# Edge features and destinations of a chunk in one load, and a seventh instead of an eighth of the halves with a tile fetched row by row, in a graph layer on one core

## The chip, the core and the metric

The kernel runs on one core of one Trainium2 chip. The time is device microseconds for one execution; what is compared is the median of several. Before the change it is 1943.45 us (three runs, 1941.76 to 1945.05).

## What is computed

One layer of a graph network with 6250 nodes of 128 features and 200,000 edges of 64 features, the edges sorted by destination. Cut to what matters:

```python
h = jnp.maximum(_layernorm(x), 0.0)
msg_in = jnp.concatenate([h[src], h[dst], e], axis=-1)       # 128 + 128 + 64
messages = jax.nn.silu(msg_in @ w1 + b1) @ w2 + b2
messages = messages * jax.nn.sigmoid(msg_in @ wg + bg)
agg = jax.ops.segment_sum(messages, dst, num_segments=n) / jnp.maximum(deg, 1.0)[:, None]
return x + jax.nn.silu(jnp.concatenate([h, agg], axis=-1) @ wu + bu)
```

## The kernel before, in words

**Tables.** The products of h with the node parts of w1 and wg are made once a node and stored in DRAM: src_table and dst_table, one row of 256 numbers (1 KB) a node. An edge then needs one row of each and its own product with the edge part of the weights.

**Chunks and halves.** The edges go in 196 chunks (CHUNKS) of 8 tiles of 128 edges; a chunk has two halves of 4 tiles, 391 halves in all, numbered p. The buffers of the edges (lhs, dst_row, rhs, hot, count) exist twice and alternate by chunk; those of a half (zp, sig, act_T, msg, mp) alternate by half.

**Destinations.** Since the edges are sorted, the destinations of a chunk lie in a window of 64 nodes (WINDOW). The chunk's operand lhs has 128 partitions: the lower 64 hold the transposed edge features, the upper 64 a one-hot matrix of the destinations within the window. rhs holds the edge weights below and the window's 64 rows of dst_table above, so one product adds both parts. The one-hot rows come about in place: SyncE loads the 1024 destinations of the chunk, repeated on 64 partitions, into the upper half of lhs (dst_row, line 906), and VectorE compares them with the partition's node (hot_rows, line 1084). A second form of the one-hot matrix (hot_cols, line 1091) serves to add the messages up.

**Source rows.** GpSimd gathers the rows of src_table for one tile at a time, 128 rows by an indirect DMA (line 978), into a ring of RING = 7 chunks; before it opens a ring place it waits for the sigmoids of the half that used it (line 984). In 48 halves (DIRECTS), the second half of every fourth chunk from chunk 7 on, the last tile isn't gathered. Its 128 rows are fetched one by one into direct[0] or direct[1] by SyncE (64 rows) and ScalarE (64 rows), each row by a DMA of its own of 1 KB (fetch_rows, line 889). The addresses stand in SBUF, and each queue reads 16 at a time into registers (places, line 879). SyncE spreads its 64 rows over 4 chunks, 16 behind each chunk's loads; ScalarE issues 8 behind each half's sigmoid.

**Order of the work.** Each engine has its own unrolled program in a fixed order; semaphores join them. For a chunk c SyncE waits until TensorE has finished the products of chunk c-2, whose buffers the loads overwrite (line 915, z_done), and then issues the load of the destinations (906), of the edge features (908) and of the window (911), and then its rows. TensorE's order around a half is: products of act_T with w2 for half p (1280), then for half p+2 the gates' products with lhs (1250), the gathered rows transposed in (1262), the product that ends z (1264), then the messages of half p are added up (1294). Before the first half of a chunk TensorE waits for lhs_in, which counts the edge features' and the window's DMA, and for hotT_done of hot_rows (lines 1247 and 1248). VectorE runs hot_rows of chunk c+1 behind a_mul of chunk c's first half; hot_rows waits for dst_in, which counts the destinations' DMA alone (line 1083).

**Other loads.** Once every eight chunks SyncE stores a pair of tiles of dst_table (869), once every sixteen it reads x back (853) and stores a group of output (860).

Of the kernel before, what the change touches and what calls it, by code (L numbers as in the profile page):

```python
# [15 lines left out]
SPAN = 4  # L16
DIRECTS = CHUNKS // SPAN - 1
ENGINE_ROWS = P // 2
# [59 lines left out]
def direct_chunk(j):  # L78

    return SPAN * j + 2 * SPAN - 1  # L80
# [77 lines left out]
def gnn_program(nc, x, src_cols, src_direct, dst_rows, dst_cols, dst_first, e_ch, w_z, w_sq, biases, out):  # L158
# [10 lines left out]
    e_rows = e_ch.rearrange("c f n -> (c f) n")  # L169

    ctx = ExitStack()
    with ctx:
# [548 lines left out]
        lhs_in = [sem(f"lhs_in{k}") for k in range(2)]  # L721
        dst_in = [sem(f"dst_in{k}") for k in range(2)]
# [160 lines left out]
        def fetch_rows(eng, kind, row0, j, rows, at):  # L883


            if rows.start == 0 and j >= 2:
                eng.wait_ge(sig_done, 2 * direct_chunk(j - 2) + 2)
            for r in range(row0 + rows.start, row0 + rows.stop):
                eng.dma_start(direct[j % 2][r:r + 1, :].bitcast(u8), src_bytes[ds(at[r % 16], ROW_BYTES)].unsqueeze(0)) \  # L889
                    .then_inc(direct_in[j % 8], 16)  # L890
                if r % 16 == 15:
                    last = r + 1 == row0 + ENGINE_ROWS
                    places(kind, j + 1 if last else j, row0 if last else r + 1, at)
# [7 lines left out]
        with nc.Block() as block:  # L901

            @block.sync
            def _(sp):
                def load_edges(c, k):
                    sp.dma_start(dst_row[k], dst_rows[ds(c, 1), :].to_broadcast([WINDOW, CHUNK])) \  # L906
                        .then_inc(dst_in[k], 16)
                    sp.dma_start(lhs[k][0:ED, :], e_rows[ds(c * ED, ED), :]).then_inc(lhs_in[k], 16)  # L908

                def load_window(base, k):  # L910
                    sp.dma_start(rhs[k][WINDOW:P, :], dst_table[ds(base, WINDOW), :]).then_inc(lhs_in[k], 16)  # L911

                def windowed():
# [7 lines left out]
                    for c in range(2, CHUNKS):  # L921
# [17 lines left out]
                def general():  # L939
                    store_dst(sp, range(DST_EARLY, QUADS))  # L940
                    all_dst_stored(sp)
                    for k in range(2):
                        sp.wait_ge(dst_in[k], 16)
                        sp.wait_ge(lhs_in[k], 32)
                    with sp.Fori(0, CHUNKS) as c:
                        sp.wait_ge(g_start, TILES * c + 1)
                        sp.sem_inc(read_up, 1)
                        sp.dma_start(g_idx, src_cols[:, ds(c * TILES, TILES)]).then_inc(g_in, 16)
                        sp.dma_start(gdst[:, :], dst_cols[:, ds(c * TILES, TILES)]).then_inc(g_in, 16)
                        sp.dma_start(lhs[0][0:ED, :], e_rows[ds(c * ED, ED), :]).then_inc(g_in, 16)  # L950
# [73 lines left out]
            def _(act):  # L1024
                def windowed():
# [9 lines left out]
                    def some_rows(p):  # L1035
                        j, rows = p // (2 * SPAN), direct_share(p % (2 * SPAN), 2 * SPAN)
                        if j < DIRECTS:
                            fetch_rows(act, mybir.EngineType.Activation, ENGINE_ROWS, j, rows, at)
# [3 lines left out]
                    places(mybir.EngineType.Activation, 0, ENGINE_ROWS, at)  # L1042
# [192 lines left out]
            def _(pe):  # L1235
                def windowed():
                    def z_products(p):
# [8 lines left out]
                        if p % 2 == 0:  # L1246
                            pe.wait_ge(lhs_in[k], 32 * (c // 2 + 1))
# [148 lines left out]
```

## Time and profile before

| | before |
|---|---|
| median of 3 runs | 1943.45 us |
| the profiled execution, its own time | 1940.28 us |
| its span, first to last instruction | 1938.5 us |
| mean granted TensorE clock | 0.985 |
| TensorE matmul busy | 1807.1 us, 93% |
| VectorE / ScalarE / GpSimd busy | 70% / 24% / 74% |
| gathers from src_table | 837 into gath + 646 into xs = 1483 |
| rows issued one by one | 3072 by SyncE, 3072 by ScalarE |
| DMA moved | 346.68 MB, 179 GB/s |

The span is that of the one profiled execution; sums are made against it. GpSimd's busy time counts a gather's 0.95 us and not the gap behind it. SyncE has no arithmetic and no busy time: its work is seen in its queue's instructions (SPq), and how long it waited in a view of its own. A row of a timeline merges like instructions that follow one another: "x16" are sixteen, and the time is from the first one's start to the last one's end.

### The profile page before, as it was taken

The numbers are of one execution on the slowest core, as the hardware profiler recorded it, in microseconds if no ns is written. First come the engines' busy times: TensorE is split into PE (matmuls) and PEld (weight loads), VectorE is DVE, ScalarE is ACT, GpSimd is POOL, SyncE is SP. The second block draws the span as 40 slices with busy tenths as digits, with TensorE's granted clock in tenths as the row PEclk, the third lists the DMA queues.
The fourth block names the chain that finished last, engine by engine and source line by source line (L and its number), as shares of the span: only waits on it lengthen the run. The fifth ranks groups of instructions, "written<-read, shape, count | busy, mean of one in ns | idle before, by whom it ended". The sixth has DMA issues, their size and how long they took to land.

```text
span 1938.5 us, 48339 instructions
## 1 busy us (share of the span) xinstructions
PE 1807.1 (93%) x13119; PEld 1566.8 (81%) x13119; DVE 1353.6 (70%) x2537; ACT 469.0 (24%) x520; POOL 1442.5 (74%) x1529
## 2 busy tenths in 40 slices
PE   7799999999989999999999989999999999998997
PEld 6588878778778887888888778888777888887886
DVE  7567767667657776777667666777766776775776
ACT  5422222222222222222222222222222222221222
POOL 7677777777777777777777777777777777777773
PEclk9899999999999999999999999999999999999999
DMA  9566667776667776777776767767766777776774
GB/s 314 146 173 179 176 176 186 176 180 173 170 172 177 183 183 169 186 183 176 181 177 175 182 170 177 185 171 190 185 170 169 184 182 177 185 182 164 179 186 106
DMA packets 165960, 346.68 MB, mean 179 GB/s; under 512 B 41366, under 2 KB 92244, under 8 KB 165684
## 3 DMA queue, kind: packets, MB, share of 16 engines
q0 software_dynamic: 72208, 196.57, 40.1%
q1 hardware_dynamic: 86004, 143.02, 28.8%
q10 hardware_dynamic: 7472, 3.94, 1.0%
q8 instruction: 107, 1.75, 0.4%
q14 instruction: 169, 1.38, 0.3%
HBM read 327.38 MB, written 16.00 MB: 177 GB/s over the span
## 4 chain that ended last, share of the span: by engine, by line
PE 36%; SPq 26%; DMA 21%; issue 7%; DVE 4%; POOL 2%; ACT 2%; ACTq 1%; DVEq 0%; POOLq 0%
DMA rhs<-dst_table 20%; SPq L889 14%; PE zp L1250 8%; PE zp L1264 7%; PE mp L1280 6%; PE sum_p L1294 6%; SPq L879 4%; PE zp L1262 4%; SPq L908 3%; SPq L906 2%; SPq L911 2%; PE mp L621 2%; ACT sig L1033 1%; POOL xs L978 1%; POOL gath L978 1%
## 5 line engine op out<-in xcount | busy, mean ns | idle before, releaser
L978 POOL DMA_INDIRECT gath<-src_table,idx x837 | 794.3, 949 | 255.5 <-issue 250.6
L978 POOL DMA_INDIRECT xs<-src_table,idx x646 | 614.3, 951 | 205.4 <-issue 191.8
L1033 ACT ACTIVATE sig<-zp 128x1024 f32<-128x1024 f32 x391 | 400.7, 1025 | 1397.6 <-DVE zp L1110 829.0
L1294 PEld LDWEIGHTS sum_p<-hot,msgs 128*128 128x128 f32 x3126 | 411.8, 193 | 189.2 <-issue 177.9
L1250 PE MATMUL zp<-rhs,lhs 128*128 128x128 f32 x3126 | 425.1, 279 | 92.2 <-DMA rhs<-dst_table 84.9
L1131 DVE TENSOR_TENSOR msgs<-mp,sig 128x512 f32<-128x512 f32 x391 | 269.5, 689 | 294.2 <-PE mp L1280 285.5
L1250 PEld LDWEIGHTS zp<-rhs,lhs 128*128 128x128 f32 x3126 | 384.6, 193 | 109.5 <-DMA rhs<-dst_table 107.5
L1280 PEld LDWEIGHTS mp<-w_square,aT 128*128 128x128 f32 x3126 | 410.6, 192 | 10.6 <-issue 0.6
L1280 PE MATMUL mp<-w_square,aT 128*128 128x128 f32 x3126 | 411.9, 275 | 0.0
L1264 PE MATMUL zp<-lhs,rhs 128*128 128x512 f32 (+1 forms) x782 | 405.8, 601 | 0.0
L1294 PE MATMUL sum_p<-hot,msgs 128*128 128x64 f32 x3126 | 396.2, 270 | 3.4 <-DVE msgs L1131 3.4
L1084 DVE TENSOR_SCALAR_CACHE_REDUCE lhs<-lhs,own_node 64x1024 f32<-64x1024 uint16 x196 | 250.6, 1279 | 141.0 <-DMA lhs<-in_dst_rows 135.7
L1123 DVE TENSOR_TENSOR aT<-zp,sig 128x512 f32<-128x512 f32 x391 | 268.9, 688 | 92.7 <-ACT sig L1033 88.0
L621 PE MATMUL mp<-b_parts,ones_bf 128*128 128x512 bf16 x404 | 153.1, 379 | 6.3 <-DVE dcol L590 4.2
L1110 DVE TENSOR_TENSOR zp<-zp,gath 128x512 f32<-128x512 f32 x216 | 147.5, 683 | 8.3 <-PE zp L1250 1.7
L1091 DVE TENSOR_TENSOR hot<-fixed,drel 128x512 f32<-128x512 f32 x196 | 133.5, 681 | 0.0
L1262 PE MATMUL zp<-ident,gath 128*128 128x128 f32 x837 | 128.6, 276 | 0.1
L1264 PEld LDWEIGHTS zp<-lhs,rhs 128*128 128x128 f32 x782 | 120.2, 194 | 0.0
L1110 DVE TENSOR_TENSOR zp<-zp,xs 128x512 f32<-128x512 f32 (+1 forms) x167 | 113.9, 682 | 6.7 <-PE zp L1250 1.7
L1262 PEld LDWEIGHTS zp<-ident,gath 128*128 128x128 f32 x837 | 100.3, 143 | 0.3 <-DMA gath<-src_table,idx 0.3
L1262 PE MATMUL zp<-ident,xs 128*128 128x128 f32 x646 | 99.1, 275 | 0.0
L1262 PEld LDWEIGHTS zp<-ident,xs 128*128 128x128 f32 x646 | 77.2, 143 | 0.1
(114 smaller groups left out, 771.4 us busy)
## 6 DMA issues: line engine op xcount, KB each, us to landing
lhs<-in_dst_rows SPq DMA_DIRECT2D x196, 256.0 KB
lhs<-in_e_ch SPq DMA_DIRECT2D x196, 256.0 KB
direct<-src_table ACTq DMA_DIRECT2D x3072, 1.0 KB
direct<-src_table SPq DMA_DIRECT2D x3072, 1.0 KB
gath<-src_table,idx POOLq DMA_INDIRECT x837
rhs<-dst_table SPq DMA_DIRECT2D x196, 64.0 KB
xs<-src_table,idx POOLq DMA_INDIRECT x646
src_table<-sums SPq DMA_DIRECT2D x12, 512.0 KB
```

Source lines behind the costliest of these rows:

```text
L889: eng.dma_start(direct[j % 2][r:r + 1, :].bitcast(u8), src_bytes[ds(at[r % 16], ROW_BYTES)].unsqueeze(0)) \
L978: return pool.indirect_dma_start(out=to, out_offset=None, in_=table[:, :], in_offset=bass.IndirectOffsetOnAxis(ap=index, axis=0))
L1033: nc.scalar.activation(flat(sig[p % 2]), zp[p % 2][:, :], ACT.Sigmoid).then_inc(sig_done, 1)
L1084: nc.vector.tensor_scalar(lhs[k][WINDOW:P, :], dst_row[k].bitcast(u16)[:, 0::2], own_node[WINDOW:P, c:c + 1], None, ALU.is_equal, ALU.add, ...
L1110: last = nc.vector.tensor_tensor(z[:, 0:n, :], z[:, 0:n, :], gath[c % RING][:, tiles[0]:tiles[0] + n, D:2 * D], ALU.add)
L1123: nc.vector.tensor_tensor(act_T[b][:, 0:w], zp[b][:, 0:w], flat(sig[b])[:, 0:w], ALU.mult) \
L1131: nc.vector.tensor_tensor(flat(msg[b])[:, 0:w], mp[b][:, 0:w], flat(sig[b])[:, HALF * P:HALF * P + w], ALU.mult).then_inc(msg_done, 1)
L1250: last = nc.tensor.matmul(z[:, HALF * P + i * D:HALF * P + (i + 1) * D], lhs[k][:, t * P:(t + 1) * P], rhs[k][:, D:2 * D], start=(i == 0 a ...
L1262: nc.tensor.matmul(z[:, i * P:(i + 1) * P], rows, ident[:, :], start=(i == 0), stop=False, is_transpose=True, skip_group_check=True)
L1264: nc.tensor.matmul(z[:, 0:n * P], rhs[k][:, 0:D], lhs[k][:, tiles[0] * P:(tiles[-1] + 1) * P], start=False, stop=True, skip_group_check=Tr ...
L1280: last = nc.tensor.matmul(mp[b][:, i * D:(i + 1) * D], act_T[b][:, i * P:(i + 1) * P], w2_sb, start=False, stop=True, skip_group_check=True)
L1294: last = nc.tensor.matmul(sp_[:, 0:WINDOW], msg[b][:, i, :], hot[c % 2][:, t, :], start=(p % 2 == 0 and i == 0), stop=True, skip_group_che ...
```

## The change

The host lays the edge features and 64 copies of the chunk's destinations (as 32-bit integers, seen as floats) behind one another in one array of 196 x 128 x 1024 numbers. SyncE loads a chunk of it by one DMA into all 128 partitions of lhs. Its semaphore edges_in is what hot_rows and TensorE now wait for; the window has one of its own, window_in. The value that marks repeated edges in the last chunk becomes 65535 instead of -1; VectorE reads the lower 16 bits of each number, in which the two are the same.

A tile is fetched by single rows in the second half of a chunk after every 7 halves instead of 8: 54 tiles instead of 48. Each engine still takes 64 rows of a tile, now spread over 7 steps of a half (9 or 10 rows) on ScalarE and over two such steps for each chunk (18 or 19 rows) on SyncE.

```diff
-SPAN = 4
-DIRECTS = CHUNKS // SPAN - 1
-ENGINE_ROWS = P // 2
+STEPS = 7
+DIRECTS = (2 * CHUNKS - 2 * STEPS) // STEPS
+SP_ROWS, ACT_ROWS = 64, 64
...
 def direct_chunk(j):
-    return SPAN * j + 2 * SPAN - 1
+    return (STEPS * (j + 2) - 2) // 2
...
-def direct_share(step, steps):
-    return range(ENGINE_ROWS * step // steps, ENGINE_ROWS * (step + 1) // steps)
+def direct_share(share, step, steps):
+    return range(share * step // steps, share * (step + 1) // steps)
...
                 def load_edges(c, k):
-                    sp.dma_start(dst_row[k], dst_rows[ds(c, 1), :].to_broadcast([WINDOW, CHUNK])) \
-                        .then_inc(dst_in[k], 16)
-                    sp.dma_start(lhs[k][0:ED, :], e_rows[ds(c * ED, ED), :]).then_inc(lhs_in[k], 16)
+                    sp.dma_start(lhs[k][:, :], e_rows[ds(c * P, P), :]).then_inc(edges_in[k], 16)
 
                 def load_window(base, k):
-                    sp.dma_start(rhs[k][WINDOW:P, :], dst_table[ds(base, WINDOW), :]).then_inc(lhs_in[k], 16)
+                    sp.dma_start(rhs[k][WINDOW:P, :], dst_table[ds(base, WINDOW), :]).then_inc(window_in[k], 16)
...
-                        j, step = (c + 2) // SPAN - 1, (c + 2) % SPAN
-                        if 0 <= j < DIRECTS:
-                            fetch_rows(sp, mybir.EngineType.SP, 0, j, direct_share(step, SPAN), at)
+                        for j, step in (divmod(2 * c - 4, STEPS), divmod(2 * c - 3, STEPS)):
+                            if j < DIRECTS:
+                                fetch_rows(sp, mybir.EngineType.SP, 0, SP_ROWS, j, direct_share(SP_ROWS, step, STEPS), at)
...
                     def some_rows(p):
-                        j, rows = p // (2 * SPAN), direct_share(p % (2 * SPAN), 2 * SPAN)
+                        j, rows = p // STEPS, direct_share(ACT_ROWS, p % STEPS, STEPS)
...
                     def hot_rows(c):
                         k = c % 2
-                        dve.wait_ge(dst_in[k], 16 * (c // 2 + 1))
+                        dve.wait_ge(edges_in[k], 16 * (c // 2 + 1))
...
                         if p % 2 == 0:
-                            pe.wait_ge(lhs_in[k], 32 * (c // 2 + 1))
+                            pe.wait_ge(edges_in[k], 16 * (c // 2 + 1))
+                            pe.wait_ge(window_in[k], 16 * (c // 2 + 1))
                             pe.wait_ge(hotT_done, c + 1)
...
+    dst_copies = np.broadcast_to(dst_rows[:, None, :], (CHUNKS, WINDOW, CHUNK)).astype(np.int32)
...
-        "e_ch": e.transpose(0, 2, 1),
+        "e_dst": np.concatenate([np.ascontiguousarray(e.transpose(0, 2, 1)).view(np.int32), dst_copies], axis=1).view(np.float32),
```

On SyncE, two chunks of the edge loop before, around a store of dst_table (TENSOR_LOAD direct_at is places, the ISA row the window's base):

```order
L906 DMA lhs<-in_dst_rows 64x1024 [waits z_done,pair_stored]
L908 DMA lhs<-in_e_ch 64x1024
L911 ISA
L911 DMA rhs<-dst_table 64x256
L889 DMA direct<-src_table 1x1024 x16
L879 TENSOR_LOAD direct_at
L869 DMA dst_table<-dcol 128x2x256 [waits pair_staged]
L906 DMA lhs<-in_dst_rows 64x1024 [waits z_done]
L908 DMA lhs<-in_e_ch 64x1024
L911 ISA
L911 DMA rhs<-dst_table 64x256
L889 DMA direct<-src_table 1x1024 x16
```

The same place now:

```order
L906 DMA lhs<-in_e_dst 128x1024 [waits z_done,pair_stored]
L909 ISA
L909 DMA rhs<-dst_table 64x256
L889 DMA direct<-src_table 1x1024 x5
L879 TENSOR_LOAD direct_at
L889 DMA direct<-src_table 1x1024 x13
L869 DMA dst_table<-dcol 128x2x256 [waits pair_staged]
L906 DMA lhs<-in_e_dst 128x1024 [waits z_done]
L909 ISA
L909 DMA rhs<-dst_table 64x256
```

A chunk has one load fewer, 18 rows here instead of 16, and the addresses are read between the rows instead of always behind them.

On ScalarE, three halves of the loop before:

```order
L1033 ACTIVATE sig<-zp 128x1024
L889 DMA direct<-src_table 1x1024 x8
L1033 ACTIVATE sig<-zp 128x1024
L889 DMA direct<-src_table 1x1024 x8
L879 TENSOR_LOAD direct_at
L1033 ACTIVATE sig<-zp 128x1024
```

and now:

```order
L1031 ACTIVATE sig<-zp 128x1024
L889 DMA direct<-src_table 1x1024 x10
L879 TENSOR_LOAD direct_at
L1031 ACTIVATE sig<-zp 128x1024
L889 DMA direct<-src_table 1x1024 x9
L1031 ACTIVATE sig<-zp 128x1024
```

Behind a sigmoid stand 9 or 10 rows instead of 8, and the reading of addresses comes 4 times in 7 halves instead of 4 in 8.

## Rows read from the trace of the kernel before

**Rows 1.** The page: busy us, share of the span and instructions of each engine.

```profile
PE 1807.1 (93%) x13119; PEld 1566.8 (81%) x13119; DVE 1353.6 (70%) x2537; ACT 469.0 (24%) x520; POOL 1442.5 (74%) x1529
```

**Rows 2.** Timeline of GpSimd (start us, us, engine line op, [idle before]): gathers from src_table.

```profile
52.83 0.95 POOL L978 DMA_INDIRECT xs<-src_table,idx  x1 [8.43 <-DMA src_table<-sums]
...
1912.95 0.94 POOL L978 DMA_INDIRECT xs<-src_table,idx  x1 [0.30 <-issue]
```

**Rows 3.** The page: the chain that ended last, shares of the span.

```profile
PE 36%; SPq 26%; DMA 21%; issue 7%; DVE 4%; POOL 2%; ACT 2%; ACTq 1%; DVEq 0%; POOLq 0%
DMA rhs<-dst_table 20%; SPq L889 14%; PE zp L1250 8%; PE zp L1264 7%; PE mp L1280 6%; PE sum_p L1294 6%; SPq L879 4%; PE zp L1262 4%; SPq L908 3%; SPq L906 2%; SPq L911 2%; PE mp L621 2%; ACT sig L1033 1%; POOL xs L978 1%; POOL gath L978 1%
```

**Rows 4.** Timeline of SyncE's queue, quiet stretch: a chunk's program, and the eighth load.

```profile
1245.17 0.49 SPq L906 DMA_DIRECT2D lhs<-in_dst_rows  x1
1245.71 0.60 SPq L908 DMA_DIRECT2D lhs<-in_e_ch  x1
1246.50 0.49 SPq L911 DMA_DIRECT2D rhs<-dst_table  x1
1247.09 5.35 SPq L889 DMA_DIRECT2D direct<-src_table  x16
...
1306.90 0.48 SPq L906 DMA_DIRECT2D lhs<-in_dst_rows  x1
```

**Rows 5.** By source line: count, ns min/median/max, first and last start; then ScalarE's timeline.

```profile
L1084 DVE TENSOR_SCALAR_CACHE_REDUCE lhs<-lhs,own_node x196: 1278/1279/1282, 61.5 to 1916.6; 64x1024 f32<-64x1024 uint16 x196
L1084 DVE DVE_READ_ACCUMULATOR lhs<-lhs,own_node x196: 81/82/85, 62.8 to 1917.8; 64x1 f32 x196
...
L908 SPq DMA_DIRECT2D lhs<-in_e_ch x196: 572/590/1410, 17.1 to 1909.5; - x196
...
L879 SPq TENSOR_LOAD <-direct_at x192: 987/1266/1527, 61.2 to 1890.6; - x192
L879 ACTq TENSOR_LOAD <-direct_at x192: 1037/1352/1505, 67.5 to 1888.8; - x192
...
1263.04 2.66 ACTq L889 DMA_DIRECT2D direct<-src_table  x8
...
1273.29 5.18 SPq L889 DMA_DIRECT2D direct<-src_table  x16
...
1291.29 5.71 SPq L889 DMA_DIRECT2D direct<-src_table  x16
```

**Rows 6.** Waits of SyncE's queue: us in total, times, longest.

```profile
SPq L906 <- PE zp L1264: 142.9, 76, 12.3
...
SPq L915 <- PE zp L1264: 5.7, 4, 2.4
```

**Rows 7.** Slow stretch: the chain, SyncE's loads, and VectorE and TensorE there.

```profile
1107.13 11.59 DMA rhs<-dst_table
...
1105.81 0.49 SPq L906 DMA_DIRECT2D lhs<-in_dst_rows  x1
...
1135.83 0.49 SPq L906 DMA_DIRECT2D lhs<-in_dst_rows  x1
...
1115.78 1.28 DVE L1084 TENSOR_SCALAR_CACHE_REDUCE lhs<-lhs,own_node 64x1024 f32<-64x1024 uint16 x1 [1.44 <-DMA lhs<-in_dst_rows]
...
1118.76 1.16 PE L1250 MATMUL zp<-rhs,lhs 128*128 128x128 f32 x8 [1.39 <-DMA rhs<-dst_table]
```

**Rows 8.** Waits of all engines: us in total, times, longest.

```profile
DVE lhs L1084 <- DMA lhs<-in_dst_rows: 135.7, 117, 7.7
...
PE zp L1250 <- DMA rhs<-dst_table: 84.9, 64, 3.6
```

**Rows 9.** DMA: a queue's share, its rows, and the slow stretch (last two: DMA share, GB/s).

```profile
q10 hardware_dynamic: 7472, 3.94, 1.0%
...
L889 ACTq DMA_DIRECT2D direct<-src_table x3072: 234/235/629, 73.8 to 1897.4; - x192
...
1100.00:1180.00 80.00, 70.13 (x513) 60.28 (x511) 51.76 (x92) 16.90 (x17) 60.45 (x65) 1.00 0.68 172
```

More of the change, by code:

```diff
@@ L150, in rows_gathered, with gnn_program @@
                     if half_of(k)[0] % RING == c % RING and half_of(k)[1] == h and k <= p)
-def direct_share(step, steps):
-    return range(ENGINE_ROWS * step // steps, ENGINE_ROWS * (step + 1) // steps)
-def gnn_program(nc, x, src_cols, src_direct, dst_rows, dst_cols, dst_first, e_ch, w_z, w_sq, biases, out):
+def direct_share(share, step, steps):
+    return range(share * step // steps, share * (step + 1) // steps)
+def gnn_program(nc, x, src_cols, src_direct, dst_cols, dst_first, e_dst, w_z, w_sq, biases, out):
     fp32, bf16, i32, u16 = mybir.dt.float32, mybir.dt.bfloat16, mybir.dt.int32, mybir.dt.uint16
@@ L717, in own_to_rows @@
                 own_products(q, q % 2)
-        lhs_in = [sem(f"lhs_in{k}") for k in range(2)]
-        dst_in = [sem(f"dst_in{k}") for k in range(2)]
+        window_in = [sem(f"window_in{k}") for k in range(2)]
+        edges_in = [sem(f"edges_in{k}") for k in range(2)]
         gathered = [sem(f"gathered{j}") for j in range(2 * RING)]
@@ L881, in places, with fetch_rows @@
                     max_val=(N - 1) * ROW_BYTES, skip_runtime_bounds_check_because="indices of rows of x")
-        def fetch_rows(eng, kind, row0, j, rows, at):
+        def fetch_rows(eng, kind, row0, share, j, rows, at):
             if rows.start == 0 and j >= 2:
@@ L891, in fetch_rows @@
                 if r % 16 == 15:
-                    last = r + 1 == row0 + ENGINE_ROWS
+                    last = r + 1 == row0 + share
                     places(kind, j + 1 if last else j, row0 if last else r + 1, at)
@@ L942, in general @@
                     for k in range(2):
-                        sp.wait_ge(dst_in[k], 16)
-                        sp.wait_ge(lhs_in[k], 32)
+                        sp.wait_ge(edges_in[k], 16)
+                        sp.wait_ge(window_in[k], 16)
                     with sp.Fori(0, CHUNKS) as c:
@@ L1035, in some_rows @@
                     def some_rows(p):
-                        j, rows = p // (2 * SPAN), direct_share(p % (2 * SPAN), 2 * SPAN)
+                        j, rows = p // STEPS, direct_share(ACT_ROWS, p % STEPS, STEPS)
                         if j < DIRECTS:
-                            fetch_rows(act, mybir.EngineType.Activation, ENGINE_ROWS, j, rows, at)
+                            fetch_rows(act, mybir.EngineType.Activation, SP_ROWS, ACT_ROWS, j, rows, at)
                     act.wait_ge(direct_up, 1)
                     at = []
-                    places(mybir.EngineType.Activation, 0, ENGINE_ROWS, at)
+                    places(mybir.EngineType.Activation, 0, SP_ROWS, at)
                     for p in range(HALVES):
```

7 lines of the change are left out of this document (3 added, 4 removed).

## The prediction

> **What bounds the kernel now.** I read the engine totals first. TensorE is busy 93% of the span, so it can give little; GpSimd shows 74%, but its idle time is only the gap that stands between two gathers [rows 1]. It issues its 1483 gathers from src_table back to back, from 52.83 to 1912.95 us: 1860.1 / 1482 = 1.255 us each, and the last one starts 25.5 us before the span ends [rows 2]. So GpSimd is a bound close behind the one that ended last. A chunk costs it 7.75 gathers, 9.73 us, and the edge loop runs a little faster than that: hot_rows starts 196 times from 61.5 to 1916.6 us, 9.51 us apart [rows 5], so over the program the loop catches up with the gathers.
>
> The chain that ended last names neither. It gives 36% to TensorE, 26% to SyncE's queue and 21% to DMA, nearly all of that the transfer of a window into rhs [rows 3]. This is a ring of two chunks: TensorE finishes with the buffers of chunk c-2, SyncE issues the loads of chunk c, they land, TensorE goes on. Two stretches show two ways in which it binds.
>
> In the **quiet stretch** from 1245 to 1307 us SyncE itself is the limit. It issues the loads of eight chunks from 1245.17 to 1306.90 us, 61.73 / 7 = 8.82 us apart [rows 4]. Its own work for a chunk is 1.9 us for three DMAs, 5.2 to 5.7 us for 16 rows and 1.27 us for one load of addresses [rows 4, 5], which is 8.4 to 8.9: it hardly waits. Over the whole program it waited for TensorE ahead of a chunk's loads only 76 + 4 times in 194 [rows 6]; in the other 114 chunks its own program sets when the loads go out.
>
> In the **slow stretch** from 1105 to 1136 us the transfer is the limit. Loads go out 10.0 us apart (1105.81 to 1135.83, three steps); the window issued at 1107.13 takes 11.59 us to land and TensorE starts 0.04 us later. The destinations have landed 2.9 us before that: VectorE, which sat waiting for them, starts on them at 1115.78 [rows 7]. VectorE lost 135.7 us so in total, TensorE 84.9 in its matmul rows [rows 8].
>
> **The change, part by part.** Durations are from the one profiled execution, 1940.28 us with a span of 1938.5; the median of the runs shown, 1943.45, is 3.2 us above it.
>
> *Six tiles fewer by gather.* 6 x 1.255 = 7.5 us less on GpSimd. This is off the chain while the edge loop is no faster, so I book nothing; it is the most that the change can win, since GpSimd would then end the program.
>
> *Rows on SyncE.* 384 more rows, spread so that a chunk has 18.3 where it had 16: 2.29 more. Sixteen take 5.18 to 5.71 us, 0.324 to 0.357 each; I take 0.33, near the usual one: 0.75 us a chunk. One load of addresses for 16 rows adds 0.143 x 1.27 = 0.18 us [rows 4, 5]. As the order of instructions shows, they now stand within a chunk's rows too, which changes no sum.
>
> *One DMA fewer for a chunk.* From the start of the first load's issue to that of the second is 0.54 us, and that goes away [rows 4]. The one that is left, 128 rows of 4 KB, is priced like the dearer of the two, 0.590 us; that it could cost 0.1 more stays in the upper bound. SyncE in all: 0.75 + 0.18 - 0.54 = **+0.39 us a chunk**. Where it never waits, that is time of the program: 114 x 0.39 = +44 us. In the other 80 chunks it waited 148.6 us, 1.9 each, and 0.39 disappears in that. The bounds: all of it hidden, 0, to 114 x (0.82 + 0.22 + 0.1 - 0.54) = +68.
>
> *Destinations no longer land first.* hot_rows (1.28 + 0.08 us on VectorE [rows 5]) must follow the whole 512 KB load and come before TensorE's first gates product. In the slow stretch its end was at 1117.06, hidden 1.7 us ahead of the window. Now it starts somewhere between the old landing of the destinations (1115.78) and that of the window (1118.72). At the late end TensorE starts 1.36 us later; at the early end, with the window issued 0.54 sooner, 0.54 earlier. I take the centre, +0.41, since nothing in the trace dates the landing of the edges' half. A load closes a ring of two chunks, so half counts for each: 80 x 0.41 / 2 = +16 us, bounds -22 to +54. The Trainium skill ("DMA: Bandwidth & Descriptors", Rules for kernel authors) says that two transfers to disjoint halves of the partitions serialise over the same engines and that one of 128 partitions should be used; by that rule the merging is a plain gain, this term would be its lower bound, and no trace here has both forms.
>
> *VectorE and ScalarE.* Six halves more split z_add in two. ScalarE issues 9.14 rows in a half at 0.33 and 0.57 of a 1.35 us load of addresses, 3.8 us in all, where 8 rows took 2.66 us [rows 5]. A half lasts 4.4 us or more, so sigmoids cover it; should halves get shorter than that, ScalarE would be late next. Booked: +1.
>
> *Reuse of direct.* SyncE's last share of a tile is now issued two chunks ahead of its use instead of three. Two chunks less the 7 us of issuing leave 12 us, as much as a window needed to land in the slow stretch. I book nothing, but this is the thin spot.
>
> **Sum:** 44 + 16 + 1 = +61 us on 1940.3, so 2001; as a median, 3 more: **2004 us**.
>
> **The rivals.**
> *Faster: GpSimd ends it.* If merging shortens the ring (its lower bound) and TensorE's waits pay for SyncE's extra rows, the loop stays at 9.5 us or below, and the program ends 7.5 us earlier: 1943.5 - 7.5 = 1936. For it: SyncE has 149 us of waits against a net of 384 x 0.33 + 24 x 1.27 - 194 x 0.54 = +52 us. Against it: the waits lie in other chunks than the lateness. Chance 0.20.
> *No change.* The waits take up the 52 us, but the loop does not speed up: 1943. Chance 0.12.
> *Slower through the transfers themselves.* ACT's queue moved 7472 packets in 1.0% of 16 engines' span, 0.01 x 16 x 1938.5 = 310 us, for 3072 rows and little else, so 0.10 us for a row [rows 9]. If all rows ran on one DMA engine, 32 rows would fill it for 3.2 us of every 9.5, on top of its part of a mean share of 0.68 [rows 9]: just about full. Each added row then lengthens every chunk: 4.57 x 0.10 = 0.46 us, 194 x 0.46 = +89, so 2033. For it: landings of 11 to 12 us while the engines are on average 0.68 busy, as if a part of every load were held up. Against: nothing in the views tells engines apart. Chance 0.25. The Trainium skill ("DMA: Bandwidth & Descriptors", Why a DMA increments its semaphore by 16 and not by 1) states the mechanism: a DMA of one row from SyncE or ScalarE uses one engine, and always the lowest-numbered. The long landings agree with it, and no view shows it directly.
>
> **The numbers.** Forecast 0.43 (SyncE-bound, 2004), engine-bound 0.25, faster 0.20, no change 0.12. About 0.2%, 4 us, is what can be told from no change. So faster 0.20, same 0.12, slower 0.68. The two slower cases reach from 1965 (44 us less the ring's 22) to 2066 (68 + 54 + 1 above the median). The range must take in 1936 to leave no more than 2 in 10 out, and I cut it above at 2050: 1935 to 2050. The slower cases alone: 1965 to 2060.
>
> **What would show it.** SyncE's waits for TensorE fewer than 76 and below 143 us, and its loads in the quiet stretches 9.2 us apart; VectorE's wait for the load above 135.7 us, and TensorE's start following hot_rows instead of the window; 1477 gathers, 1.255 us apart where GpSimd does not wait; at (61 / 194) + 9.51 = 9.82 us a chunk the loop would be slower than the 7.71 gathers of a chunk, 9.68 us, so that GpSimd begins to wait for sigmoids to free its ring of seven chunks. Waits of TensorE or VectorE for direct would mean that the thin spot has given. I am wrong if SyncE still waits as long as before, or if the last gather starts within 26 us of the end and the span is under 1938.

## The result, and the profile after

The change takes 1949.5 us (median of 13 runs, 1948.34 to 1953.62), the kernel before in the same comparison 1935.46 us (13 runs). The ratio is 1.0064, 95% interval 1.005 to 1.0078: slower by 0.6%, where +3% was forecast. The profiled execution took 1948.54 us, its span is 1946.7, against 1938.5 before. Since the medians of before lie at 1935 to 1939 in these comparisons and its profiled execution took 1940.28, the two spans show about 8 of the 12 to 14 us.

The page after, first the engine totals, then the chain that ended last (by engine, by line), which answer to [rows 1, 3]:

```profile
PE 1804.0 (93%) x12924; PEld 1572.9 (81%) x13119; DVE 1359.0 (70%) x2543; ACT 467.7 (24%) x520; POOL 1433.7 (74%) x1523
...
PE 43%; SPq 19%; DMA 14%; issue 9%; ACTq 6%; DVE 5%; ACT 3%; DVEq 0%
DMA lhs<-in_e_dst 13%; SPq L889 12%; PE zp L1249 9%; PE mp L1279 9%; PE zp L1263 9%; PE sum_p L1293 7%; PE zp L1261 4%; ACTq L889 4%; SPq L879 4%; ACT sig L1031 2%; ACTq L879 2%; SPq L909 1%; PE mp L621 1%; DMA rhs<-dst_table 1%; DVE lhs L1082 1%
```

SyncE's queue has gone from 26% of the chain to 19%, and the transfer on it is now the combined load (13%) instead of the window (1%, before 20%). SyncE was not made later. Its instructions by source line (count, ns min/median/max, first and last start):

```profile
L906 SPq DMA_DIRECT2D lhs<-in_e_dst x196: 328/362/1315, 16.7 to 1917.1; - x196
...
L909 SPq DMA_DIRECT2D rhs<-dst_table x196: 474/489/1157, 55.6 to 1917.7; - x196
...
L879 SPq TENSOR_LOAD <-direct_at x216: 989/1269/1468, 61.8 to 1876.0; - x108
L879 ACTq TENSOR_LOAD <-direct_at x216: 1043/1328/1960, 68.1 to 1872.5; - x108
```

The combined DMA takes 0.362 us to issue, less than either half did (0.49 and 0.590 [rows 4, 5]); together the two halves and the window took 1.33 us from the first start to the third, now 0.55 from first to second. A stretch of SyncE's queue, for [rows 4]; the eighteen rows of 7.1 to 7.2 us hold one load of addresses each:

```profile
1251.46 0.36 SPq L906 DMA_DIRECT2D lhs<-in_e_dst  x1
1252.01 0.51 SPq L909 DMA_DIRECT2D rhs<-dst_table  x1
1252.63 7.19 SPq L889 DMA_DIRECT2D direct<-src_table  x18
1259.87 0.36 SPq L906 DMA_DIRECT2D lhs<-in_e_dst  x1
...
1268.27 0.36 SPq L906 DMA_DIRECT2D lhs<-in_e_dst  x1
```

Two chunks in a row are 8.4 us apart here, where 9.2 was foretold and 8.8 was the mean of seven before. Over the program a chunk takes 9.55 us (hot_rows starts from 62.2 to 1924.8), against 9.51 before and 9.82 foretold. The waits (us in total, times, longest), for [rows 6, 8]:

```profile
DVE lhs L1082 <- DMA lhs<-in_e_dst: 156.0, 107, 6.5
...
PE zp L1249 <- DVE lhs L1082: 68.5, 75, 5.6
...
PE zp L1249 <- DMA rhs<-dst_table: 3.9, 2, 2.2
...
DVE aT L1121 <- ACT sig L1031: 234.6, 297, 5.5
...
SPq L906 <- PE zp L1263: 131.5, 61, 11.3
```

and two of the kernel before:

```profile
DVE aT L1123 <- ACT sig L1033: 88.0, 201, 6.2
...
PE zp L1250 <- DVE lhs L1084: 6.5, 1, 6.5
```

VectorE waits 20 us more for the load, and TensorE waits for hot_rows instead of the window, as foretold, but no longer than before (68.5 + 3.9 against 84.9 + 6.5). New is VectorE's wait for the sigmoids, 234.6 us where it was 88.0. GpSimd waits for sigmoids no more than before (7.9 us in total, 9.8 before). Its last gather, the transfers by queue (packets, MB, share of 16 engines), and the first two of these queues before:

```profile
1901.40 0.94 POOL L976 DMA_INDIRECT xs<-src_table,idx  x1 [0.30 <-issue]
...
q0 software_dynamic: 71920, 195.79, 35.3%
q1 hardware_dynamic: 83644, 143.41, 23.8%
q10 hardware_dynamic: 8240, 4.34, 1.1%
...
q0 software_dynamic: 72208, 196.57, 40.1%
q1 hardware_dynamic: 86004, 143.02, 28.8%
```

The gathers end 11.5 us earlier than before (1912.95), yet the program ends 8 us later: from the last gather to the end of the span it is 45.3 us instead of 25.5. The queues of the gathers (q0) and of SyncE (q1) took 40.1% and 28.8% of the engines' time before, with nearly the same bytes; together they have dropped from 69 to 59%. What is late is seen in one of the places where the chain passes through a load, then VectorE and TensorE there:

```profile
1189.98 12.50 DMA lhs<-in_e_dst
...
1189.98 0.36 SPq L906 DMA_DIRECT2D lhs<-in_e_dst  x1
...
1202.51 1.28 DVE L1082 TENSOR_SCALAR_CACHE_REDUCE lhs<-lhs,own_node 64x1024 f32<-64x1024 uint16 x1 [4.01 <-DMA lhs<-in_e_dst]
...
1203.94 1.13 PE L1249 MATMUL zp<-rhs,lhs 128*128 128x128 f32 x8 [1.72 <-DVE lhs L1082]
```

The load needs 12.50 us, as the window did in the slow stretch of before (11.59 [rows 7]), though the engines are less busy on the mean. That is the question of the experiments.

### The profile page after: what moved, and what is told of

Read it like the earlier page. It is cut to its first block, busy times and chain, and to the rows that moved or that the text cites. A ratio compares the mean times of both kernels' runs of the same rounds, so it can differ in the third digit from the quotient of the medians.

```text
span 1946.7 us, 49532 instructions
## 1 busy us (share of the span) xinstructions
PE 1804.0 (93%) x12924; PEld 1572.9 (81%) x13119; DVE 1359.0 (70%) x2543; ACT 467.7 (24%) x520; POOL 1433.7 (74%) x1523
## 4 chain that ended last, share of the span: by engine, by line
PE 43%; SPq 19%; DMA 14%; issue 9%; ACTq 6%; DVE 5%; ACT 3%; DVEq 0%
DMA lhs<-in_e_dst 13%; SPq L889 12%; PE zp L1249 9%; PE mp L1279 9%; PE zp L1263 9%; PE sum_p L1293 7%; PE zp L1261 4%; ACTq L889 4%; SPq L879 4%; ACT sig L1031 2%; ACTq L879 2%; SPq L909 1%; PE mp L621 1%; DMA rhs<-dst_table 1%; DVE lhs L1082 1%
## 5 line engine op out<-in xcount | busy, mean ns | idle before, releaser
L976 POOL DMA_INDIRECT xs<-src_table,idx x640 | 606.2, 947 | 202.8 <-issue 193.2
L1031 ACT ACTIVATE sig<-zp 128x1024 f32<-128x1024 f32 x391 | 400.4, 1024 | 1411.2 <-DVE zp L1108 671.6
L1249 PE MATMUL zp<-rhs,lhs 128*128 128x128 f32 x3126 | 425.1, 280 | 74.1 <-DVE lhs L1082 68.5
L1121 DVE TENSOR_TENSOR aT<-zp,sig 128x512 f32<-128x512 f32 x391 | 269.7, 690 | 238.9 <-ACT sig L1031 234.6
L1082 DVE TENSOR_SCALAR_CACHE_REDUCE lhs<-lhs,own_node 64x1024 f32<-64x1024 uint16 x196 | 250.6, 1279 | 161.8 <-DMA lhs<-in_e_dst 156.0
L1108 DVE TENSOR_TENSOR zp<-zp,xs 128x512 f32<-128x512 f32 x167 | 113.1, 677 | 5.9 <-PE zp L1249 0.9
L621 PE MATMUL mp<-b_parts,ones_bf 128*128 128x512 bf16 (+2 forms) x209 | 79.2, 379 | 8.7 <-DVE dcol L590 4.4
L621 PEld LDWEIGHTS mp<-b_parts,ones_bf 128*128 128x128 bf16 x404 | 57.0, 141 | 30.2 <-DVE aT L1121 24.0
```

What stands on the lines that cost most here:

```text
L976: return pool.indirect_dma_start(out=to, out_offset=None, in_=table[:, :], in_offset=bass.IndirectOffsetOnAxis(ap=index, axis=0))
L1031: nc.scalar.activation(flat(sig[p % 2]), zp[p % 2][:, :], ACT.Sigmoid).then_inc(sig_done, 1)
L1082: nc.vector.tensor_scalar(lhs[k][WINDOW:P, :], dst_row[k].bitcast(u16)[:, 0::2], own_node[WINDOW:P, c:c + 1], None, ALU.is_equal, ALU.add, ...
L1108: last = nc.vector.tensor_tensor(z[:, 0:n, :], z[:, 0:n, :], gath[c % RING][:, tiles[0]:tiles[0] + n, D:2 * D], ALU.add)
L1121: nc.vector.tensor_tensor(act_T[b][:, 0:w], zp[b][:, 0:w], flat(sig[b])[:, 0:w], ALU.mult) \
L1249: last = nc.tensor.matmul(z[:, HALF * P + i * D:HALF * P + (i + 1) * D], lhs[k][:, t * P:(t + 1) * P], rhs[k][:, D:2 * D], start=(i == 0 a ...
```

## The experiments

Each was compared with the kernel before on the same chip; the times of before were 1937.35 (e1 to e4), 1939.42 (e5 to e8), 1939.07 (e9 to e12), 1937.62 (e13 to e16) and 1937.06 us (e17, e18). A load's semaphore rises in 16 parts, as its pieces land. From the records of the trace I took, for every load whose 16 parts can be told apart (129 to 184 of the 194), the time from issue to the 15th and to the 16th, and the mean. The table has these, the number of DMAs into direct on both queues, VectorE's wait for that load, TensorE's wait for gathers (its matmul rows), and the median:

```
                            row      15th  16th  VectorE  TensorE   median   ratio
                               DMAs   us    us   waits us waits us      us
before                         6144  4.43  8.57   135.7     0          -
change                         6912  4.39  8.68   156.0     0      1949.5   1.0064
e1  merging only               6144  4.09  4.38     0      91.2    1936.1   0.9981
e2  rows only                  6912  4.45  8.26   190.6     0      2054.8   1.0587
e3  two loads, no broadcast    6144  4.21  7.70    83.6    32.4    1936.8   0.9987
e4  80 and 48 rows             6912  4.21  4.50   488.4     0      2206.9   1.1372
e5  32 addresses, both         6912  4.33  9.14   191.0     0      1964.9   1.0126
e6  32 addresses, SyncE        6912  4.40  8.93   148.1     0      1953.4   1.0072
e7  32 addresses, ScalarE      6912  4.39  8.91   180.9     0      1956.8   1.0085
e8  merging, 32 addresses      6144  4.01  4.35     0      91.5    1933.5   0.9959
e9  even shares of ScalarE     6912  4.36  9.10   193.0     0      1955.0   1.0085
e10 ScalarE spared 16 of 64    6102  4.22  4.56    50.9    69.5    1924.7   0.9933
e11 SyncE spared 16 of 64      6102  4.09  4.40     0      75.3    1925.4   0.9933
e12 rows in four pieces        6912  4.39  8.76   163.5     0      1951.0   1.0055
e13 17 rows in one DMA         6048  4.17  4.43     0      75.7    1926.5   0.9937
e14 three DMAs of 17           6156  4.19  4.68     0      73.7    1926.6   0.9929
e15 three DMAs of 16           6210  4.20  4.64     0      69.8    1926.7   0.994
e16 50 tiles                   6400  4.24  5.30     9.9    80.2    1931.4   0.996
e17 rows of 64 bytes           6912  4.38  6.15    51.8    42.3    1929.0   0.9942
e18 50 tiles, 32 addresses     6400  4.15  4.99     3.7    84.0    1933.4   0.9971
```

(In before, e2 and e3 the load is the destinations' DMA. The DMAs of several rows in e10, e11 and e13 to e15 are counted as one each; of one row there are 6048 in e10, e11 and e15 and 5994 in e13 and e14.) Two things are to be seen. First, the 15th part is there after 4.0 to 4.5 us in every kernel; only the sixteenth differs. Second, where it is early TensorE waits for gathers: GpSimd ends the program. The exception is e4, where SyncE's program is the limit.

The one-row DMAs themselves are late together with that part. From the issue of a tile's last row to the last landing on the tile's semaphore it is, as a median over the tiles, 8.7 us in the change, 8.6 in before and 8.8 in e2, but 3.8 in e1, 3.7 in e11, 2.6 in e4, 4.3 in e16 and 5.8 in e17. No record names an engine; that the rows and one part of each load share one is what these two delays, which come and go together, say.

### The two parts alone

**e1**: the change with the 48 tiles of before. **e2**: the 54 tiles with the three loads of before (the edit stands for e1; e2 has the loads of the diff above undone).

```diff
-STEPS = 7
-DIRECTS = (2 * CHUNKS - 2 * STEPS) // STEPS
+STEPS = 8
+DIRECTS = (2 * CHUNKS - STEPS) // STEPS
```

> The one load of 512 KB a chunk, and the rows as before (48 tiles, 16 rows a chunk and 8 a half). Before and the change measured 1935.5 and 1949.5 us as medians. Theory A, ScalarE's longer row program costs the time: no loss here, 1925 to 1936 us, and VectorE's wait for sigmoids back near 88 us from 235. Theory B, VectorE's one-hot rows come late since they wait for the whole load: 1945 to 1955 us, and TensorE waits 60 us or more for hot_rows, as in the change. Theory C, the added rows load a DMA engine: no loss here, as A, but the sigmoid wait is no sign of it.

> Three loads a chunk as before, and a tile of every seventh half by rows (54 tiles, 18.3 rows a chunk). Theory A: slower than the change, since SyncE also keeps its third DMA (0.76 us a chunk more on SyncE): 1960 to 2010 us, VectorE's wait for sigmoids above 200 us. Theory B: as before, 1932 to 1940 us. Theory C: 1950 us or more, with landings of the window longer than in the kernel before and the sigmoid wait near 88 us.

Merging alone: 1936.1, 0.9981 [0.9964, 0.9997]. Rows alone: 2054.8, +5.9%. In e1 the chain that ended last is GpSimd's, and TensorE waits for its gathers:

```profile
POOL 44%; PE 29%; issue 16%; DMA 3%; DVE 3%; ACTq 2%; ACT 2%; POOLq 0%; DVEq 0%
...
PE zp L1261 <- DMA gath<-src_table,idx: 52.3, 55, 2.2
...
PE zp L1261 <- DMA xs<-src_table,idx: 38.9, 38, 1.8
...
SPq L906 <- PE zp L1263: 270.6, 164, 11.8
```

SyncE waits 297 us (270.6 and 26.4 behind the first rows) instead of 149: the 149 us that 194 x (0.54 + 0.590 - 0.362) = 194 x 0.77 gives. So the merging gives much more room than the 0.2% that the time shows; GpSimd caps it. The time is the upper end of what theories A and C foretold; B is out. In e2 the rows cost 117 us in the medians and 105 in the spans, more than theory A's range; C's open range holds it, but not the sigmoid wait that C gave (172.7 us, not near 88). The prediction's terms for rows alone, 0.75 + 0.18 us in each of 114 chunks, give 106. The number fits, the count of chunks does not: SyncE now waits ahead of 36 chunks only, so 158 are its own. Its work grows by 384 x 0.33 + 24 x 1.27 = 157 us and its waits shrink by 64, which leaves 93 of the 105. +5.9% and -0.2% make +0.6% together, since the surplus that merging makes and GpSimd hides in e1 pays for most of the rows.

**e3** takes apart what in the merging does it: 48 tiles, the host's copies of the destinations, but two DMAs of 64 partitions.

```diff
-sp.dma_start(lhs[k][:, :], e_rows[ds(c * P, P), :]).then_inc(edges_in[k], 16)
+sp.dma_start(lhs[k][WINDOW:P, :], e_rows[ds(c * P + ED, WINDOW), :]).then_inc(dst_in[k], 16)
+sp.dma_start(lhs[k][0:ED, :], e_rows[ds(c * P, ED), :]).then_inc(edges_in[k], 16)
```

> The rows as before, the destinations from the host's 64 copies, but as two DMAs with two semaphores, destinations first. Against the kernel before only the address differs that the destinations are read from. If the broadcast of one 4 KB row of DRAM is what lengthens the packets (median of a 4 KB packet of the gathers 220 ns before, 162 ns in the change), they are near 162 ns here and the time is 1925 to 1935 us; if the merging into one DMA does it, they stay near 220 ns and the time is that of before, 1935 us.

1936.8, 0.9987 [0.9969, 1.0006]. Reading 64 copies instead of one row repeatedly gives nothing; the queues of e3 (packets, MB, share) are still those of before, and behind them stand those of e1:

```profile
q0 software_dynamic: 72208, 196.57, 40.1%
q1 hardware_dynamic: 86004, 143.02, 29.5%
...
q0 software_dynamic: 72208, 196.57, 35.4%
q1 hardware_dynamic: 82868, 143.01, 23.5%
```

It is the one DMA over 128 partitions that shortens the packets, those of the gathers too: a packet of 4 KB has a median of 220 ns on the gathers' queue and 244 on SyncE's in e3, and of 159 on both in e1, worked out from all their records. The Trainium skill ("DMA: Bandwidth & Descriptors", Rules for kernel authors) says of two transfers to disjoint halves of the partitions that they serialise, and tells to "Use one 128-partition transfer". The runs agree with the advice: beyond the issue that is saved, the packets of the gathers get shorter too.

### Is it SyncE's or ScalarE's program?

**e4** gives SyncE 80 rows of a tile and ScalarE 48.

```diff
-SP_ROWS, ACT_ROWS = 64, 64
+SP_ROWS, ACT_ROWS = 80, 48
```

> The change with 80 rows of a tile on SyncE and 48 on ScalarE. Theory A: ScalarE's program is shorter by 2.3 rows a half (0.75 us), so VectorE's wait for sigmoids falls from 235 us to 120 or less; SyncE gets 4.6 rows a chunk more, 1.5 us. If ScalarE alone was the cost, 1935 to 1945 us; if SyncE was at its limit too, slower than the change, 1980 us or more, with few waits of SyncE for TensorE left. Theory C: no change, 1949 us, the rows are as many as in the change.

2206.9 us, +13.7%. SyncE waits only 39 us and is 62% of the chain: beyond its surplus, each microsecond of its program is one of the time. Its work grows by 54 x (16 x 0.33 + 1.27) = 354 us, its waits shrink by 95, and the time grows by 257. Here the 16th part lands after 4.50 us, with as many one-row DMAs in a time that is 13% longer.

**e5 to e8** read 32 addresses at a time instead of 16 (e5 on both engines, e6 SyncE, e7 ScalarE; e8 is e1 with it on both).

```diff
-direct_at[2 * j + r // 64:2 * j + r // 64 + 1, r % 64:r % 64 + 16]
+direct_at[2 * j + r // 64:2 * j + r // 64 + 1, r % 64:r % 64 + AT_ONCE[kind]]
```

> The change, but each queue reads 32 row addresses in one load instead of 16, so half of the 216 loads of 1.27 us (SyncE) and 1.33 us (ScalarE) go, if a load of 32 takes as long as one of 16. Theory S (SyncE's program is the limit of the change) and theory A (ScalarE's is) both expect a gain here; gathers would then end the program at about 1901 + 23 us after the span's start, some 1926 us. If neither is the limit (theory H: hot_rows waits for the whole load), 1946 to 1950 us as the change.

> 32 addresses a load on SyncE alone: 0.72 us a chunk less for SyncE. Theory S: most of the gain of both, 1926 to 1935 us, SyncE's waits for TensorE well above 131 us, VectorE's wait for sigmoids still near 235 us. Theory A: no gain, 1945 us or more. Theory H: as A.

> 32 addresses a load on ScalarE alone: 0.38 us a half less for ScalarE, and halves with 9 or 10 rows and a load come half as often. Theory A: 1926 to 1940 us, VectorE's wait for sigmoids falls from 235 us to below 150. Theory S: 1945 us or more, though that wait may fall too. Theory H: as S.

> One load a chunk, 48 tiles by rows as in the kernel before, and 32 addresses a load on both queues. With the merging alone the chain that ended last was GpSimd's gathers (44%), so neither S nor A is at work: 1934 to 1938 us, the same as the merging alone.

The load on SyncE and its wait in e6 (by source line, then waits):

```profile
L881 SPq TENSOR_LOAD <-direct_at x108: 1882/2188/2412, 62.5 to 1867.7; - x108
...
SPq L908 <- PE zp L1265: 170.9, 76, 11.3
```

SyncE's program is shorter by 216 x 1.27 - 108 x 2.19 = 38 us, its wait in this row longer by 39, and the time is 1953.4: nothing gained. So SyncE's program does not set the time of the change. Nor does ScalarE's, which e7 shortens by 216 x 1.33 - 108 x 2.29 = 40 us (1956.8, its interval overlaps the change's). e5, with both shortened, is slower than the change (1.0126 [1.0095, 1.0158]) and its sixteenth part later (9.14 us); no run shows why. e8 is 0.9959 [0.9935, 0.9983] and leaves nothing out; its interval overlaps that of e1.

**e9** gives ScalarE 11, 8, 11, 8, 9, 8, 9 rows behind its sigmoids, fewer where the addresses are read.

```diff
+ACT_FROM = [0, 11, 19, 30, 38, 47, 55, 64]
-j, rows = p // STEPS, direct_share(ACT_ROWS, p % STEPS, STEPS)
+j, rows = p // STEPS, range(ACT_FROM[p % STEPS], ACT_FROM[p % STEPS + 1])
```

> The change with ScalarE's 64 rows of a tile divided 11, 8, 11, 8, 9, 8, 9 over its 7 halves instead of 9, 9, 9, 9, 9, 9, 10: the halves that also read addresses (1.33 us) get 8 rows (9 in one) and last 4.0 us instead of 4.3 to 4.6, the work is the same. Theory A (ScalarE's long halves make sigmoids late): VectorE's wait for sigmoids falls from 235 us to below 180 and the time by 3 to 10 us against the change. Theory H (hot_rows waits for the whole load): no change within 2 us. Theory C (rows load one DMA engine): no change.

1955.0, ratio 1.0085 [1.0058, 1.0112]: no gain. VectorE still waits 204.9 us for sigmoids. The bunches of work on ScalarE are not it either.

**e10 and e11** leave out work: the last 16 of the 64 rows of a tile, on ScalarE or on SyncE, are replaced by one DMA of 16 fixed rows that aren't the tile's. A tile is fetched every 3.5 chunks, so this is 4.6 DMAs a chunk.

```diff
+if kind == mybir.EngineType.Activation and r - row0 >= 48:
+    if r - row0 == 48:
+        eng.dma_start(direct[j % 2][r:r + 16, :], src_table[16 * j:16 * j + 16, :]).then_inc(direct_in[j % 8], 16)
```

> The change with the last 16 of ScalarE's 64 rows of each tile replaced by one DMA of 16 rows that lie together in the table (other rows than the reference's, so the sources of those edges are left wrong): 15 row DMAs a tile fewer on ScalarE, 5 us in 7 halves. Theory A: nothing but the gathers is left, 1925 to 1932 us. Theory H: 1945 us or more. Theory C: part of the gain, since 2.1 rows a half fewer go to the engines, 1935 to 1945 us, and the same as with SyncE spared.

> The same with SyncE's last 16 rows of each tile (again other rows than the reference's): 15 row DMAs a tile fewer on SyncE, ScalarE as in the change. Theory A: at most 5 us better than the change, since 38 us less for SyncE had brought nothing. Theory H: 1945 us or more. Theory C: 1935 to 1945 us, the same as with ScalarE spared.

1924.7 and 1925.4, both 0.9933 [0.991, 0.9957 at most]. Both take 24 us off, whichever engine is spared. They are equal, as theory C said, but come out 10 us below its range. With e6 and e7, which shortened either program and gained nothing, that excludes both programs as the cause and leaves what the two share. In e11:

```profile
POOL 42%; PE 29%; issue 16%; ACTq 6%; DVE 4%; ACT 2%; DMA 2%; POOLq 0%; DVEq 0%
...
DVE aT L1125 <- ACT sig L1035: 141.3, 175, 5.6
...
1901.69 0.95 POOL L980 DMA_INDIRECT xs<-src_table,idx  x1 [0.30 <-issue]
```

The last gather starts where it does in the change (1901.69 and 1901.40), but the span ends 21.9 us behind it instead of 45.3. This is the 7.5 us of six gathers, now had: 1936.1 - 7.5 = 1928.6 by the sum, 1925 measured.

### What of the rows' DMAs is it?

**e12** was to cut each row into four pieces for four DMA engines.

```diff
-eng.dma_start(direct[j % 2][r:r + 1, :].bitcast(u8), src_bytes[ds(at[r % 16], ROW_BYTES)].unsqueeze(0))
+eng.dma_start(direct[j % 2][r:r + 1, :].bitcast(u8).rearrange("p (k b) -> p k b", k=4),
+              src_bytes[ds(at[r % 16], ROW_BYTES)].rearrange("(k b) -> k b", k=4).unsqueeze(0))
```

> The change with each row's DMA described as 4 pieces of 256 B, which should go to 4 DMA engines instead of one. Theory C: the loads land earlier, VectorE's wait for the load falls from 156 us to below 110, and the time by 5 us or more. Theories A and H: no gain; small pieces may cost as much as they bring. If the landings of a row's DMA show no more than one engine, the pieces were joined again and the run says nothing.

1951.0, the change's time; but the trace still has 3456 packets of 1024 bytes for ScalarE's rows, as many as rows, so the pieces had been joined again, and the run decides nothing.

**e13 to e15** leave SyncE's last 17 or 16 rows of a tile out, as e11, and put bytes back: one DMA of 17 rows (e13), three of 17 (e14), three of 16 (e15; two of the three go to a buffer that nothing reads).

```diff
+if kind == mybir.EngineType.SP and r >= 47:
+    if r == 47:
+        eng.dma_start(direct[j % 2][r:r + 17, :], src_table[17 * j:17 * j + 17, :]).then_inc(direct_in[j % 8], 16)
```

> The change with the last 17 of SyncE's 64 rows of each tile replaced by one DMA of 17 rows that lie together (other rows than the reference's). 17 is divided by no number up to 16 but 1, so by theory C (one DMA engine is full of rows) its 17 rows all go where single rows go, while SyncE issues as little as when it was spared with 16 rows over 16 engines (1925.4 us, load landed 4.4 us after its issue, 8.6 in the change). Theory C, by bytes: back to 1940 us or more and landings of 7 us or more. Theory C, by the number of DMAs (each row's own completion fills the engine): 1925 us and 4.4 us as there. Theory S2 (issuing on the queues is the cost): 1925 us.

> The same, with two more DMAs of 17 rows each a tile into a spare tile (nothing reads them): 34 rows more on the one engine, 9.7 a chunk, for 2 issues. Theory C, by bytes: far into the queueing, landings of 9 us or more, 1950 us or more. Theory C by number of DMAs, or S2: 1925 to 1930 us.

> The control: the same with DMAs of 16 rows, which spread over 16 engines, one each (again other rows). Same bytes and same number of issues. All theories: 1925 to 1930 us and landings near 4.5 us; if this one is slow too, it is the bytes at large and not one engine.

1926.5, 1926.6 and 1926.7. The bytes of the rows that were left out cost nothing when one DMA brings them, nor do three times as many. How many engines such a DMA used can be counted, as each engine closes its share with a packet of 4 bytes. SyncE's queue (packets, MB, share) in e13 and e15:

```profile
q1 hardware_dynamic: 82780, 143.41, 23.8%
...
q1 hardware_dynamic: 87100, 145.19, 24.5%
```

The change has 83644. In e13 17 DMAs of a tile become one and 864 = 54 x 16 packets are gone, all of 4 bytes: a DMA of 17 rows has one closing packet, so it ran on one engine, like a single row. In e15 the three DMAs of 16 rows have 16 each. So e13 and e14 did put 17 and 51 rows of a tile on one engine, as their expectations had it, and the forecast by bytes failed; which engine it was, no record names.

**e16** is complete: 50 tiles, one every seven and a half halves, so 6400 one-row DMAs and 1481 gathers.

```diff
-STEPS = 7
-DIRECTS = (2 * CHUNKS - 2 * STEPS) // STEPS
+STEPS2 = 15
+DIRECTS = (4 * CHUNKS - 2 * STEPS2) // STEPS2
```

> A right version between the merging alone (48 tiles, 16 rows a chunk on each engine) and the change (54 tiles, 18.3): a tile after every 7.5 halves, 50 tiles, 17.1 rows a chunk, one load a chunk. GpSimd's bound falls by 2 x 1.25 = 2.5 us against the merging alone, to 1933 us. Theory C: it stays below the threshold (34.1 rows a chunk against 32 and 36.6) if landings stay under 6 us, then 1931 to 1936 us; if they rise to 8 us, 1940 us or more. Theory S2: 1940 us, halfway.

1931.4, 0.996 [0.9939, 0.998], 18 us below the change: the 16th part lands after 5.30 us, and TensorE waits for gathers again.

**e17** keeps the number and takes the bytes. From the third tile on a row's DMA brings 64 of its 1024 bytes, so most of those tiles' source rows is left out.

```diff
+size = ROW_BYTES if j < 2 else 64
-eng.dma_start(direct[j % 2][r:r + 1, :].bitcast(u8), src_bytes[ds(at[r % 16], ROW_BYTES)].unsqueeze(0))
+eng.dma_start(direct[j % 2][r:r + 1, 0:size // 4].bitcast(u8), src_bytes[ds(at[r % 16], size)].unsqueeze(0))
```

> The change, with the same 6912 DMAs of one row at the same places, but from the third tile on each brings only the first 64 bytes of its row instead of 1024; the rest of the row stays what it was, so part of the computation is left out. In the profile after, the 15th of the 16 parts of a chunk's load lands 4.4 us after the issue and the 16th at 8.7, while with 16 rows a chunk left out of either queue the 16th is there at 4.6. Theory A, the number of one-row DMAs fills that one part (each costs a fixed time however small): the time stays at 1945 to 1951, the 16th part still lands after 8 us or more, ratio about 1.006. Theory B, the bytes of the rows fill it (at 0.10 us a row, most of it for the kilobyte): the 16th lands by 5 us and the time falls to about 1925 to 1930, ratio 0.994.

(The expectation says "16 rows a chunk left out"; it is 16 of a tile, 4.6 a chunk.) 1929.0, 0.9942 [0.9921, 0.9964]; the 16th part lands after 6.15 us, between the two forecasts, and the time is that of the bytes' theory. In the waits:

```profile
DVE aT L1122 <- ACT sig L1032: 210.9, 247, 5.5
...
DVE lhs L1083 <- DMA lhs<-in_e_dst: 51.8, 45, 2.7
```

So both count: with all the DMAs but a sixteenth of the bytes, most of the loss is gone, but the 16th part is still later than the 4.4 to 4.7 of the merged kernels with some 6100. The packets' own time does not tell this. A row's two packets take on average 75 ns in e1, 85 in the change and 33 in e17 (ScalarE's queue); all rows on one engine would fill 24, 30 and 12% of it, an estimate. e17 has the least and yet a later part than e1 (6.15 against 4.38 us). A one-row DMA thus holds something up beyond the time of its packets, and that goes by the number. The first row says one thing more: VectorE waits 210.9 us for sigmoids here at 1929.0 us, and 204.9 in e9 at 1955.0. That wait does not set the time.

**e18** is e16 with 32 addresses at a time on SyncE.

> The version with 50 tiles (a tile every seven and a half halves), which gave 1931.4, and SyncE reading 32 addresses at a time instead of 16. Theory A (SyncE's program isn't what limits; GpSimd and the one-row DMAs do): the same within 2 us, ratio 0.996, with SyncE's wait ahead of a chunk's loads 30 us longer than its 216.7. Theory B (SyncE's own lateness costs what is left above 1925): 1927 to 1929, ratio 0.994.

1933.4, 0.9971 [0.9956, 0.9986]; SyncE waits 45 us longer (275 against 230), and nothing is gained, as in e6.

## Why the prediction came out as it did

Direction right, size not: +61 us in the sum, some +12 to +14 measured. The step that failed is the largest term, +44 us for SyncE's program, and it failed twice. Its part for the DMA that goes away was too small (0.54 us where 0.77 were saved). And the path was wrong: with the merged load SyncE's program is not what the end waits for (e6), and the loss, 24 us against e11, is that of loads whose sixteenth part lands late. That the direction came out right is luck for this mechanism. By the prediction's own steps:

- **Six tiles fewer by gather**: mechanism right, the win booked at nothing. It was there to be had (e10 and e11, which leave rows out), and the change loses it since the loop no longer keeps up with the gathers.
- **Rows and addresses on SyncE**, +0.93 us a chunk: right as work of SyncE (e2, e4). That 114 chunks pay it is not shown: in e2 158 did, and waits gave part of it back.
- **One DMA fewer**, -0.54 us: mis-sized. I priced the combined DMA like the dearer half, 0.590 us, and put only a dearer one in the bound. It takes 0.362 us, so SyncE saves 0.77. With that alone the term would be 114 x 0.16 = +18 us and the sum +35, still more than double what was measured. Over the whole program SyncE's work grows by 384 x 0.33 + 24 x 1.27 - 149 = 8 us; and e6, 38 us shorter and no faster, shows that its program is not the path.
- **Destinations no longer land first**, +16 us: TensorE does follow hot_rows, but its waits there and on the window went from 91 to 72 us. The term compared moments of one stretch and took the other landings as given.
- **VectorE and ScalarE**, +1: VectorE's wait for sigmoids rose by 147 us, which I had not foretold. It does not set the time (e9, e17). Neither TensorE nor VectorE waited for direct: the thin spot held.
- **GpSimd would begin to wait for sigmoids**: no, it needed 9.82 us a chunk and 9.55 came. In e2, with 10.05, it did wait, 95 us.
- **What would show it**: SyncE's waits fell as said (61 times, 131.5 us), VectorE's rose as said (156.0), and neither sign of being wrong came. They could not tell the forecast from the slower rival; the distance of the loads could (9.2 foretold, 8.4 found).

Of the rivals, **slower through the transfers themselves** named the mechanism. One of the 16 parts of a load is late while 15 are not, the one-row DMAs are late with it, and it comes early as soon as such DMAs are taken away, from either queue. The Trainium skill ("DMA: Bandwidth & Descriptors", Why a DMA increments its semaphore by 16 and not by 1) says that a DMA issued from SyncE or ScalarE that runs on fewer than 16 engines takes the lowest-numbered ones. A row runs on one here (one packet of 1024 bytes and one that closes it), and 15 parts at 4.4 us with one at 8.7 agree with all rows sharing an engine. But the rival's price fell: 0.46 us for every chunk, +89 us, took the engine for full before and every added row for time. Before, one part was late too (8.57 us), merging ended that (e1, 4.38), and the rows brought it back (8.68). The cost of that is 24 us, the change against e11.

**Faster: GpSimd ends it**, 1936: that is where the merging alone came to stand (e1, 1936.1), and e11, with six gathers fewer too and some rows left out, came to 1925. The change itself misses it by the late sixteenth part.

So the account of the change is: the merging makes the engines' packets shorter and SyncE's program 149 us shorter; the rows use up the second and, on one engine, what the first had won. Then the end is again a ring in which the load lands last. What is shown is that the number of one-row DMAs in a time makes one part of the load late, and that this costs the 24 us. What stays open: what in a one-row DMA takes the time, of which a part goes by its number and a part by its bytes (e17 lies between), while 17 rows in one DMA on one engine cost nothing (e13, e14); and why e5 is slower than the change.

## What to carry to other kernels

Look at how long the last of a load's 16 parts lands behind the fifteenth: where it is several microseconds, a mean share of 0.6 hides it, and small transfers that share one engine are the first thing to look for. Add such transfers only until it shows: with the merged load 48 tiles took 1936.1 us (e1), 50 took 1931.4 (e16, the intervals of the two ratios overlap) and 54 took 1949.5. And where an engine caps the time, a part tried alone hides its worth: the merging was worth 0.2% alone and 5% with the rows, which without it cost 5.9%. Where the rows lie together and one DMA can bring them (e13: 17 rows), the cost goes though the bytes stay.

## What the runs showed of the hardware

- One DMA of 128 x 4 KB is issued in 0.362 us, its halves of 64 partitions in 0.485 and 0.590 (e3); a packet of 4 KB takes 159 to 164 ns in the kernels with the one, on the gathers' queue too, and 213 to 244 with the two (medians).
- The addresses: 16 registers in 1.27 us, 32 in 2.19 on SyncE (e6), 1.33 (the change) and 2.31 (e8) on ScalarE.
- With the merged load the sixteenth part lands at 4.4 to 4.7 us with 5994 to 6144 one-row DMAs in 1.92 to 1.94 ms, at 5.0 to 5.3 with 6400, and at 8.7 with 6912 in 1.95 ms; with 6912 in 2.2 ms (e4) it is 4.50. So it turns within 8% of load, between 3.3 and 3.6 such DMAs a microsecond. With two loads instead it is at 7.7 to 8.6 us with 6144 already (e3, before).
- A DMA of 17 rows has one closing packet, one of 16 rows has 16 (e13, e15).
